# Windowed attention: the place of the maximum products among the score and value products

**Trace summary.** One profiled execution on the slowest core, in us unless ns is written; L12 is line 12 of the kernel. 1 busy time (PEld: TensorE's weight loads), 2 busy tenths in 40 slices (PEclk: granted clock), 3 DMA queues, 4 the chain that ended last, 5 costly groups with the idle time before them and its releaser, 6 DMA issues. The chain is left out here.

```text
span 6274.3 us, 106957 instructions
## 1 busy us (share of the span) xinstructions
PE 5612.9 (89%) x28078; PEld 1977.1 (32%) x28078; DVE 4342.1 (69%) x9217; ACT 3853.0 (61%) x8341; POOL 3750.5 (60%) x6810
## 2 busy tenths in 40 slices
PE   0699999897899999996999998969999989888888
PEld 0322222344222222443222223442222224334443
DVE  4577788554777887445778885547778865477776
ACT  6677777535577777336777774356777763355554
POOL 4677777313777776126777773147777751166666
PEclk9899999999899999998999999989999999899998
DMA  8111111111111111111111111111111111111111
GB/s 224 39 39 39 39 39 39 39 47 37 38 39 39 39 39 31 51 44 36 39 39 39 39 39 40 45 35 41 39 39 39 39 40 43 44 44 41 44 44 31
DMA packets 386492, 278.80 MB, mean 44 GB/s; under 512 B 88721, under 2 KB 352721, under 8 KB 386001
## 3 DMA queue, kind: packets, MB, share of 16 engines
q1 hardware_dynamic: 386000, 273.13, 18.6%
HBM read 86.17 MB, written 50.33 MB: 22 GB/s over the span
## 5 line engine op out<-in xcount | busy, mean ns | idle before, releaser
L984 DVE TENSOR_REDUCE mx<-ps 128x2 f32<-128x1024 f32 x2048 | 2413.4, 1221 | 738.8 <-PE ps L560 730.3
L828 ACT ACTIVATE work<-ps 128x512 f32<-128x512 f32 x4096 | 2227.8, 599 | 721.9 <-PE ps L572 687.7
L572 PE MATMUL ps<-work 98*128 98x512 f16 (+1 forms) x4096 | 1346.9, 385 | 32.4 <-ACT work L828 7.9
L1279 POOL TENSOR_TENSOR cv_acc<-cv_acc,cv_tmp 128x192 f32<-128x192 f32 (+1 forms) x1792 | 1126.5, 629 | 0.0
L582 PE MATMUL ps<-work,vaug 128*20 128x512 f32 x8192 | 1080.5, 599 | 36.5 <-ACT work L828 3.8
L1273 POOL TENSOR_SCALAR cv_tmp<-vT,cw 128x192 f32<-128x192 f32 (+1 forms) x2048 | 893.2, 439 | 319.7 <-POOL cv_acc L1279 319.7
L870 ACT ACTIVATE work<-ps,cols 128x512 f32<-128x512 f32 x512 | 351.8, 687 | 758.8 <-PE ps L678 755.3
L1189 POOL TENSOR_TENSOR lnr<-mv,konst 128x4 f32<-128x4 f32 (+1 forms) x320 | 64.0, 200 | 1135.5 <-DVE mv L952 1107.0
L560 PE MATMUL ps<-work 64*128 64x512 f16 x4096 | 633.3, 388 | 117.1 <-DMA work<-parts 80.2
L572 PEld LDWEIGHTS ps<-work 98*128 98x128 f16 (+1 forms) x4096 | 335.3, 97 | 1183.2 <-ACT work L828 736.1
L738 PE MATMUL ps<-work,att 128*128 128x512 f32 x1024 | 523.1, 653 | 22.9 <-DVE imgT L1154 22.9
(11 more groups left out here) (127 smaller groups left out, 6938.7 us busy)
## 6 DMA issues: line engine op xcount, KB each, us to landing
work<-parts SPq DMA_DIRECT2D x4096, 32.0 KB, 2.0
work<-in_x SPq DMA_DIRECT2D x32, 512.0 KB, 5.5
xn_scratch<-work SPq DMA_DIRECT2D x32, 512.0 KB, 4.3
work<-xn_scratch SPq DMA_DIRECT2D x128, 128.0 KB, 2.6
imgT<-xn_scratch SPq DMA_DIRECT2D x128, 128.0 KB, 2.8
imgT<-in_x SPq DMA_DIRECT2D x128, 128.0 KB, 2.7
x_scratch<-imgT SPq DMA_DIRECT2D x128, 128.0 KB, 2.3
att<-x_scratch SPq DMA_DIRECT2D x32, 512.0 KB, 4.5
```

The lines of the kernel that those rows point to most:

```text
L572: pe.matmul(ST[u % 2], kcat[0:depth_of(j), t.T.q, head(j), P * i:P * i + P], qcat[0:depth_of(j), t.T.q, head(j), :], start=True, stop=True ...
L828: act.activation(probs[:, u % 8, :], ST[u % 2], ACT.Exp).then_inc(s_exp, 1)
L984: dve.tensor_reduce(mx[:, t.M.q % 2, :, 0, 2 * g + p], SM[p], AX.X, ALU.max, negate=True) \
L1279: pool.tensor_tensor(acc[cut], acc[cut], tmp[(n - 1) % 2][cut], ALU.add).then_inc(s_cvc, 1)
```

**Timings so far.**

| | before |
|---|---|
| time, median of 3 | 6278.98 us (6265.89 to 6281.08) |
| the profiled execution | 6276.12 us, span 6274.3 us |
| TensorE matmul busy | 5612.9 us (89%) |
| VectorE busy | 4342.1 us (69%) |
| ScalarE busy | 3853.0 us (61%) |
| GpSimd busy | 3750.5 us (60%) |
| granted TensorE clock, mean of the span | 0.963 of full speed |

**Task.**

```python
qw = to_win(q) * scale
kw = to_win(k)
...
attn = jax.nn.softmax(jnp.einsum('whnd,whmd->whnm', qw, kw), axis=-1)
o = jnp.einsum('whnm,whmd->whnd', attn, vw) + lepe
```

**Change tried.** In each group the four maximum products are issued directly behind the value products (and, in group 1, the projection of v), ahead of the group's third and fourth score product, where before they came behind these two.

```diff
                         if g == 1 and t.L:
                             project_v(t)
+                        if t.M:
+                            scores_for_max(t, g)
                         if t.T:
                             scores(t, NH * g + 2)
                             scores(t, NH * g + 3)
-                        if t.M:
-                            scores_for_max(t, g)
                         if g == 0 and t.R:
                             turn_max(t)
```

**Estimate beforehand.** The prediction took ScalarE's exponential chain to set the hole behind the second score pair, which the burst leaves empty; 1.77 us a window times about 248 windows adds 440 us, giving 6715 us, range 6590 to 6790.

**Effect.**

| | before | after |
|---|---|---|
| time, median of 4 | 6280.03 us | 6724.09 us |
| lowest to highest | 6265.89 to 6289.75 us | 6721.28 to 6731.89 us |
| span of the profiled execution | 6274.3 us | 6719.7 us |
| granted TensorE clock, mean of the span | 0.963 | 0.964 |

What follows compares the result with a forecast made beforehand.

Steps and rivals of the forecast that it cites:

- The hole behind the second score pair: Behind the second score pair, the exponentials keep about 1.57 us to the next pair's last product, empty after the change.
- The place behind the values has no hole: Behind the value products, the values already fill the first hole, so the moved burst adds up to its full 0.53 us.
- The sum: Per window: 0.53 us each with projection and maximum turn, 0.3 with v transposes, 0.4 with turn-back; 1.77 us, 440 over 248.
- The reasons for the two smaller terms: Group with v transposes: 0.3 us, no reason given; 3.05 us group: 0.4, as the turn-back still fills part of the hole.
- The way in which it could have been faster: Behind the values, the second pair waits for the first exponentials and the burst fills idle time: about 6200 us, chance 0.04.

**Why the prediction was right.**

The measured 6724 us lie 9 us above the forecast of 6715 us and inside its range. Below, a slot is one turn of the attention loop; each of its four groups has a first pair of score products, the value products and a second pair, and somewhere the burst, the four maximum products, 0.54 us of TensorE. A hole is a stretch in which TensorE waits for ScalarE's exponentials with nothing else to do. The steps of the prediction, one by one:

- **The hole behind the second score pair.** The prediction put it at 1.57 us from the second score pair to the last product of the next pair, set by two exponentials on ScalarE and not by what TensorE does meanwhile. That held: it is 1.56 us after the change. With the four maximum products left out, three of the four groups of a slot were as long as with the products in the old place (3.69, 3.67 and 3.79 us), and the whole kernel took 6208 us instead of 6283. The burst had been almost free. One reading on the way was loose: 0.575 us for an exponential is a merged row of four divided by four. One takes 0.60 us, a second starts 0.49 us behind the first, and the product that waits for the second starts 0.05 us after its end; the sum stays the same.
- **The place behind the values has no hole.** The prediction said so because the second score pair started before the change as soon as the values were through. After the change the exponentials that it needs are done at 1010.57 us in the trace, and it starts at 1011.34, behind the burst, which starts at 1010.80. The Trainium skill's "PSUM — Partial Sum Buffer" (Engine vs sequencer instructions) says that matmuls start and complete in program order; by that rule a ready product can't pass the burst, and the trace agrees, with 0.54 us between the two starts.
- **The sum.** It was 0.53 us in the groups with the query-key projection and with the maximum turn, an estimated 0.3 in the group with the transposes of v and 0.4 in the one with the turn-back (the transposes of the normalised output): 1.77 us a window as the prediction has it, 1.76 if its four terms are added. In the second branch of the attention, from which it was read, the trace has 0.54, 0.54, 0.28 and 0.37, 1.73 us, so each term was within 0.03 us. In the first branch a slot grew from 14.09 to 15.91 us, 1.82 us, and the group with the transposes by 0.40 us: that term was 0.1 us too small there. The mean of the two branches is 1.77 us, and 248 windows of it make 440 us, of the 444 measured. That this is the forecast sum to the microsecond is partly luck, since a term that was short in one branch made up for terms that were long in the other.
- **The reasons for the two smaller terms.** For the turn-back group the prediction's reason held: there the turn-back fills part of the hole. Without the products this group became 0.18 us shorter than in the old place, so only some 0.37 of the burst's 0.55 us had been free. For the group with the transposes it gave none. In the second branch it is that ScalarE first makes two copies of v there, so that the exponential started 0.65 us behind its score product before the change and 0.43 us after it: 0.22 us of the delay cost nothing. The first branch has one copy less and no such slack; there the burst and the transposes had overfilled the hole by 0.14 us in the old place (3.56 us with the burst, 3.42 without).
- **The way in which it could have been faster** was that the second score pair waited for the first two exponentials, so that the burst would fill an idle stretch there. The trace had already spoken against it, and the score products show the opposite: TensorE's idle time ahead of them went from 32.4 to 392.5 us over the span.

The main cause, stated outright: the burst is 0.54 us of independent work, and TensorE starts its products in the order in which they were issued. In the old place most of it cost nothing, since TensorE waited there for ScalarE anyway; it was worth 74 us in all, the difference to the kernel without the products. In the new place it delays the two score products from which ScalarE's next exponentials and the next values follow, by 0.54 or 0.55 us in three groups of a slot of the second branch and by 0.28 in the fourth, and the wait for ScalarE comes afterwards as before; there it is worth 516 us. The step from 74 to 516 us is the loss. VectorE, which reduces the maxima, was not the reason: its wait and signals stayed in the new place in the run without the products, and the time fell below that of before; and with the products there, TensorE's idle time ahead of them did not grow (117.1 us before, 115.1 after).

That the hole is made by ScalarE was tested as well. With exponentials over half of the columns the kernel took 6277 us in the new order and 6072 us in the old, 205 us apart instead of 444, each from one execution; and in the two groups with transposes or the turn-back behind the second pair the two orders were alike to within 0.1 us. What the shorter exponentials leave of the hole is one exponential of 0.38 us and the way from TensorE to ScalarE and back, 0.43 us from the start of a product to the start of its exponential and 0.15 us from its end to the next product. With the burst between the two products of the second pair the kernel took 6554 us, where 6400 were expected: the second product's exponential started 0.37 us later than before, not 0.23, and the groups with transposes and turn-back grew by 0.12 and 0.19 us where nothing was expected. The size was wrong there; that a late product makes its exponential late is the same cause.

**What to carry to other kernels.**

Where one engine issues in order and two engines take turns, mark in the trace for every independent piece of work whether the next instruction behind it was already released when the piece started. In this kernel, where it was not, the piece cost nothing up to the length of the wait. Where it was, the piece cost up to its full time: 0.54 us, but 0.28 us in the group in which the engine that waits for that instruction was itself still busy with something else. So look at both engines. Here the better place for the independent work was behind the last instruction that feeds the other engine, and not ahead of it. Do the sum group by group, over every branch of the loop.

**What the runs showed of the hardware that was not expected.**

- Two exponentials over 256 columns took 0.66 us together, at a mean of 379 ns for one, so that the second follows the first by 0.28 us; 0.33 had been expected. The Trainium skill's "ScalarE: Activation LUTs" (What ACT_TABLE_LOAD costs) has 186 ns + 0.833 ns an element for an activation with immediate scale and bias, and an overlap of 93 ns between two in a row. By it one of 256 columns takes an estimated 399 ns and one of 512 an estimated 612 ns; the traces have 379 and 599 ns, a little less, and an overlap of 0.10 us (2 x 0.38 - 0.66).
- TensorE's matmul busy time rose from 5612.9 to 5714.3 us with the same 28078 matmuls. The sum is no measure of work where the ends are modelled; the distances between starts are.
- Two score products in a row start 0.23 us apart, but from a score product to the burst behind it 0.31 us pass (1015.14 to 1015.45 before the change), and from the last product of a burst to a score product 0.31 us as well (1011.03 to 1011.34 after it). With the burst between the two products of a pair there is one change of kind more: the second started 0.86 us behind the first, where 0.23 and the burst's 0.54 make 0.77.
